# Thirteen warm-up matmuls on a preamble constant in place of ten on zeros that VectorE sets

**Trace summary.** The page is one execution under the profiler, slowest core; times in us unless marked ns, Lnnn a source line. Parts: engine busy times, 40 slices in busy tenths (PEclk is TensorE's granted clock), DMA queues, the critical chain, the costliest instruction groups (busy, mean ns, idle before and its releaser), DMA issues.

```text
span 56.9 us, 1846 instructions; the slowest of 8 cores (54.3 to 56.9 us)
## 1 busy us (share of the span) xinstructions
PE 51.1 (90%) x637; PEld 34.5 (61%) x637; DVE 43.7 (77%) x142; ACT 41.3 (72%) x87; POOL 38.6 (68%) x93
## 2 busy tenths in 40 slices
PE   1999699999999979988999999999999999999900
PEld 0341676999996747646456655564647658768400
DVE  3304482698998999999899999999999985167650
ACT  1943784188649299994967599699989999799200
POOL 4785000061499979827999985899929999678900
PEclk9999999999999999999999999999999999999999
DMA  0299930000000000000000000000000001000042
GB/s 0 71 254 251 301 123 0 0 0 0 0 0 12 0 12 0 0 0 6 0 0 12 0 0 0 0 0 12 0 0 0 0 12 41 5 0 12 0 92 46
DMA packets 2264, 1.79 MB, mean 32 GB/s; under 512 B 1232, under 2 KB 1872, under 8 KB 2256
## 3 DMA queue, kind: packets, MB, share of 16 engines
q1 hardware_dynamic: 1968, 1.46, 9.6%
q10 hardware_dynamic: 288, 0.23, 1.7%
HBM read 1.43 MB, written 0.26 MB: 30 GB/s over the span
## 4 chain that ended last, share of the span: by engine, by line
PE 71%; ACT 12%; DMA 8%; DVE 3%; issue 1%; SPq 1%; DVEq 0%; ACTq 0%
PE ps L1155 16%; PE ps L1083 11%; PE ps L1040 9%; PE ps L1134 8%; DMA xs<-x 8%; PE ps L1030 5%; PE ps L1004 3%; ACT qk L494 3%; PE ps L1073 2%; PE ps L1187 2%; ACT scaled L735 2%; PE ps L1118 2%; PE ps L1097 2%; ACT probs L757 2%; PE ps L1166 2%; PE ps L1056 2%
## 5 line engine op out<-in xcount | busy, mean ns | idle before, releaser
L888 DVE TENSOR_REDUCE block_max<-ps 128x2 f32<-128x512 f32 (+1 forms) x40 | 23.0, 631 | 0.3 <-PE ps L1083 0.2
L757 ACT ACTIVATE probs<-ps,exp_scale 128x1024 f32<-128x1024 f32 (+1 forms) x20 | 19.6, 1029 | 2.1 <-PE ps L1134 2.1
L1083 PE MATMUL ps<-qk 48*128 48x256 f16 (+1 forms) x80 | 12.6, 260 | 0.6 <-DVE block_max L888 0.3
L1155 PE MATMUL ps<-probs,v_sb 128*17 128x128 f32 (+1 forms) x216 | 9.8, 310 | 0.1
L1134 PE MATMUL ps<-qk 50*128 50x128 f16 (+1 forms) x108 | 7.5, 234 | 0.0
L1083 PEld LDWEIGHTS ps<-qk 48*128 48x128 f16 x80 | 5.3, 94 | 3.1 <-DVE block_max L888 1.4
L1155 PEld LDWEIGHTS ps<-probs,v_sb 128*17 128x17 f32 x216 | 5.0, 97 | 2.5 <-issue 0.6
L611 POOL TENSOR_TENSOR summed<-scaled,raised 128x256 f32<-128x256 f32 (+1 forms) x9 | 6.1, 701 | 0.2
L621 POOL TENSOR_TENSOR quantized<-summed,raised 128x256 bf16<-128x256 f32 (+1 forms) x9 | 6.1, 698 | 0.1
L579 POOL TENSOR_SCALAR xc<-xs,moments 128x256 f32<-128x256 f32 x4 | 1.9, 477 | 6.2 <-DVE moments L816 6.2
L1040 PE MATMUL ps<-wfold,xt_sb 128*128 128x192 f32 x32 | 5.5, 326 | 0.0
(11 more groups left out here) (137 smaller groups left out, 109.2 us busy)
## 6 DMA issues: line engine op xcount, KB each, us to landing
xs<-x SPq DMA_DIRECT2D x3, 256.0 KB, 4.9
xs<-x SPq DMA_DIRECT2D x2, 128.0 KB, 4.1
weights<-wqkv ACTq DMA_DIRECT2D x1, 192.0 KB, 4.4
out<-out_sb SPq DMA_DIRECT2D x3, 64.0 KB, 1.7
table_sb<-table SPq DMA_DIRECT2D x1, 112.0 KB, 5.0
w_sb<-wffn SPq DMA_DIRECT2D x1, 64.0 KB, 4.7
out<-out_sb ACTq DMA_DIRECT2D x1, 32.0 KB, 1.5
out<-out_sb SPq DMA_DIRECT2D x1, 32.0 KB, 1.6
```

The source lines that it names most:

```text
L757: nc.scalar.activation(probs[:, k % PR, :, 0:w].rearrange("p (g b) n -> p b g n", b=PAIR_HEADS), ps[:, low:high + 1:high - low, 0:PAIR_HEA ...
L888: nc.vector.tensor_reduce(block_max[:, i, bank_heads(b), u], words(e, PAIR_HEADS * n * P).rearrange("p (h n) -> p h n", h=PAIR_HEADS), axi ...
L1083: ins = nc.tensor.matmul(to[:, g * w:(g + 1) * w], qk[rows, i // CT, 1, g, q0:q0 + P], qk[rows, u, 0, g, 0:w], start=not has_diagonal, sto ...
L1155: ins = nc.tensor.matmul(ps[32 * h:32 * h + VC, O_BANK, at:at + n * P], v_sb[:, j + m, h, :], probs[:, k % PR, h, m * n * P:(m + 1) * n * ...
```

**Starting point.**

| | before |
|---|---|
| time, median of 3 runs | 56.89 us (56.86 to 56.92) |
| span of the profiled execution, slowest core (3) | 56.9 us |
| the other cores | 54.3 to 55.4 us |
| TensorE busy | 51.1 us (90%) |
| VectorE busy | 43.7 us (77%) |
| ScalarE busy | 41.3 us (72%) |
| GpSimd busy | 38.6 us (68%) |
| chain that ended last | PE 71%, ACT 12%, DMA 8% |

**Computes.**

```python
def reference(x, Wq, Wkv_down, Wk_up, Wv_up, weight):
    xn = _layernorm(x)
    q = (xn @ Wq)                      # 16 heads x 16
    c_kv = xn @ Wkv_down               # latent 64
    k, v = c_kv @ Wk_up, c_kv @ Wv_up
    # rotation on 12 dimensions of each head of q and k
    scores = einsum('bhqd,bhkd->bhqk', qf, kf) * 16 ** -0.5    # causal mask, softmax
    attn = einsum('bhqk,bhkd->bhqd', weights, v)
    # xb: blocks of 128; s = max|xb| / 448; q = (xb / s).astype(float8_e4m3fn); back: q * s
    ffn = quant_dequant(xn) @ quant_dequant(weight).T
    return x + attn + ffn
```

**Modification.** The `warm` step runs thirteen matmuls in place of ten, and their operands are the constant 1.0 in bfloat16 that the preamble sets, read as a broadcast, in place of `zeros_bf`. The wait for `zeros_set` moves from the head of TensorE's program to the first `hot` step. Beside that, `amax` gets one semaphore for each chunk and a form that GpSimd could run (no step of GpSimd's list uses it), and the first and last `pv` of a stage are found by their place in the list, not by their number; the lists of the other engines are not changed.

```diff
--- before.py
+++ after.py
@@ -124,7 +124,7 @@
 
 
 PE_STEPS = """
-    warm.10 fold xt.0 bound xt.1 norm xt.2 A.0 xt.3 A.1 A.2 A.3 turn.0 hot.7.t s.0.0.0 s.1.0.0 s.1.0.1 turn.1
+    warm.13 fold xt.0 bound xt.1 norm xt.2 A.0 xt.3 A.1 A.2 A.3 turn.0 hot.7.t s.0.0.0 s.1.0.0 s.1.0.1 turn.1
     s.0.0.1 s.3.0.0 s.3.0.1 hot.2.b turn.2 hot.1.t s.2.1.1 s.2.1.0 s.3.1.0 s.3.1.1 s.2.0.1 turn.3 shift.0
     s.2.0.0 unit s.4.0.0 t.0.0 t.0.1 s.4.0.1 s.5.2.1 s.4.2.1 pv.0.0 shift.1 s.4.1.0 wt s.5.2.0 t.1.0 s.5.0.0
     s.4.2.0 pv.0.1 s.4.1.1 s.5.0.1 t.1.1 xdt.0 s.5.1.0 t.1.2 s.5.1.1 ot.0 s.7.3.1 t.1.3 pv.1.0 pv.1.1 shift.2
@@ -201,8 +201,7 @@
     ffn_at = {e[1]: n for e, n in count(dve_steps, "ffn").items()}
     ffn_order = list(ffn_at)
     abs_at = {e[1]: n for e, n in count(act_steps, "abs").items()}
-    amax_at, unit_scale_at, qinv_at = ({e[1]: n for e, n in count(dve_steps, k).items()}
-                                       for k in ("amax", "scale", "qinv"))
+    unit_scale_at, qinv_at = ({e[1]: n for e, n in count(dve_steps, k).items()} for k in ("scale", "qinv"))
     quant_order = [e[1] for e in pool_steps if e[0] == "round"]
     out_order = [e[1] for e in steps(OUT_STEPS)]
 
@@ -316,8 +315,8 @@
         o_drained = [sem(f"o_drained{s}") for s in range(len(STAGES))]
         inv_ready, out_stored = map(sem, ("inv_ready", "out_stored"))
         out_ready = [sem(f"out_ready{s}") for s in range(len(STAGES))]
-        amax_ready, unit_ready, qinv_ready, abs_ready = map(
-            sem, ("amax_ready", "unit_ready", "qinv_ready", "abs_ready"))
+        unit_ready, qinv_ready, abs_ready = map(sem, ("unit_ready", "qinv_ready", "abs_ready"))
+        amax_ready = {c: sem(f"amax_ready_{c}") for c in quant_order}
         row_scales_ready = [sem(f"row_scales_ready{c}") for c in range(CHUNKS)]
         scaled_ready = {c: sem(f"scaled_ready_{c}") for c in quant_order}
         raised_ready = {c: sem(f"raised_ready_{c}") for c in quant_order}
@@ -396,8 +395,8 @@
             c = A_BANKS.index(O_BANK)
             rotated(eng, c)
 
-        def stage_last_pv(s):
-            return pv_at["pv", s, len(quads(s)) - 1]
+        def stage_pvs(s):
+            return [e for e in pe_steps if e[0] == "pv" and e[1] == s]
 
         def tiles_of_split(c, first):
             return split[:, c, first:first + CT * TILE_AT].rearrange("p (a m) -> p a m", a=CT)
@@ -440,6 +439,14 @@
             eng.wait_ge(abs_ready, abs_at[c] + 1)
             big = work_of(raised, c)
             tensor_scalar(big, big, MOST_RAISED, LEAST_RAISED, ALU.min, ALU.max).then_inc(raised_ready[c], 1)
+
+        def largest(eng, tensor_reduce, c):
+            if c == "w":
+                eng.wait_ge(wf_loaded, 16)
+            else:
+                eng.wait_ge(xc_ready[c], 1)
+            tensor_reduce(scales_of(amax, c), quant_source(c)[0], axis=AX.X, op=ALU.max,
+                          apply_absolute_value=True).then_inc(amax_ready[c], 1)
 
         def cosines(c):
             return by_cos[:, c, :, :, :] if ("sum", c) in pool_steps else projected_heads(c)
@@ -511,7 +518,7 @@
         def evict_sums(eng, copy, e):
             s = e[1]
             w = STAGES[s][1] * P
-            eng.wait_ge(pv_done, stage_last_pv(s) + 1)
+            eng.wait_ge(pv_done, pv_at[stage_pvs(s)[-1]] + 1)
             if s >= 2:
                 bank_full(eng, ("ot", s - 2))
             copy(o_sb[:, s % 2, 0:w], ps[:, O_BANK, 0:w]).then_inc(o_drained[s], 1)
@@ -637,6 +644,8 @@
                                             ALU.mult).then_inc(products_scales, 1)
                 elif e[0] == "rs":
                     scale_rows(pool, nc.gpsimd.tensor_tensor, e[1])
+                elif e[0] == "amax":
+                    largest(pool, nc.gpsimd.tensor_reduce, e[1])
                 elif e[0] == "join":
                     join_halves(pool, nc.gpsimd.tensor_tensor, e[1])
                 elif e[0] == "out":
@@ -930,16 +939,10 @@
                 elif e[0] == "out":
                     add_out(dve, nc.vector.tensor_tensor, e[1])
                 elif e[0] == "amax":
-                    c = e[1]
-                    if c == "w":
-                        dve.wait_ge(wf_loaded, 16)
-                    else:
-                        dve.wait_ge(xc_ready[c], 1)
-                    nc.vector.tensor_reduce(scales_of(amax, c), quant_source(c)[0], axis=AX.X, op=ALU.max,
-                                            apply_absolute_value=True).then_inc(amax_ready, 1)
+                    largest(dve, nc.vector.tensor_reduce, e[1])
                 elif e[0] == "scale":
                     c = e[1]
-                    dve.wait_ge(amax_ready, amax_at[c] + 1)
+                    dve.wait_ge(amax_ready[c], 1)
                     nc.vector.tensor_scalar(scales_of(unit_scale, c), scales_of(amax, c), 1.0 / FP8_MAX, None,
                                             ALU.mult).then_inc(unit_ready, 1)
                 elif e[0] == "qinv":
@@ -973,14 +976,14 @@
         @block.tensor
         def _(pe):
             early_waited = False
-            pe.wait_ge(zeros_set, 1)
+            zeros_waited = False
             for at_step, e in enumerate(pe_steps):
                 if e[0] == "warm":
 
-                    if len(e) > 2:
-                        pe.wait_ge(x_loaded[e[2]], 16)
+                    warm_rows = nc.const_aps.tensor(1.0, [P, P], BF16)
+                    warm_columns = nc.const_aps.tensor(1.0, [P, 512], BF16)
                     for _ in range(e[1]):
-                        nc.tensor.matmul(ps[:, O_BANK, :], zeros_bf[:, 0:P], zeros_bf[:, :], start=True, stop=True)
+                        nc.tensor.matmul(ps[:, O_BANK, :], warm_rows, warm_columns, start=True, stop=True)
                 elif e[0] == "hot":
 
 
@@ -993,6 +996,9 @@
                     else:
                         sums_bank_free(pe)
                         to = ps[:, O_BANK, CW:2 * CW]
+                    if not zeros_waited:
+                        pe.wait_ge(zeros_set, 1)
+                        zeros_waited = True
                     for _ in range(e[1]):
                         nc.tensor.matmul(to, zeros_bf[:, 0:P], zeros_bf[:, 0:CW], start=e[2] != "o", stop=True,
                                          skip_group_check=True)
@@ -1143,7 +1149,8 @@
                     k = pv_at[e]
                     drained(pe, ("t", s, q))
                     pe.wait_ge(v_ready[j // CT], 1)
-                    if q == 0:
+                    first, last = stage_pvs(s)[0] == e, stage_pvs(s)[-1] == e
+                    if first:
                         if s:
                             pe.wait_ge(o_drained[s - 1], 1)
                         else:
@@ -1154,8 +1161,8 @@
                         for h in range(HG):
                             ins = nc.tensor.matmul(ps[32 * h:32 * h + VC, O_BANK, at:at + n * P], v_sb[:, j + m, h, :],
                                                    probs[:, k % PR, h, m * n * P:(m + 1) * n * P],
-                                                   start=(q == 0 and m == 0),
-                                                   stop=(q == len(quads(s)) - 1 and m == blocks - 1),
+                                                   start=(first and m == 0),
+                                                   stop=(last and m == blocks - 1),
                                                    skip_group_check=True)
                     ins.then_inc(pv_done, 1)
                 elif e[0] == "ot":
```

**After the run.** The kernel needs nearly the same time, 0.4% more.

The changed kernel takes 57.14 us (median of 20 runs, 56.86 to 60.94); the kernel before took 56.86 us in 20 runs beside it. The ratio is 1.004, with a 95% interval of 1.0024 to 1.0056: slower by 0.1 to 0.3 us, where 55.6 us was forecast. The ratio leaves out runs in which a core or a die was held at a lower clock or ended far behind the others, and that has to be known here, because the profiled execution of the kernel before turns out to be one of that sort. Of the 20 runs of the changed kernel three took over 57.5 us (58.14, 58.75 and 60.94), of the 20 of the kernel before one did (59.18).

The account below looks back on a forecast made before the run. The slowest core, core 3 at 56.9 us, was taken to bound the run through TensorE's nearly unbroken chain. 56.9 - 1.6 + 0.15 = 55.4, plus 0.2 for matmuls still slow, gave 55.6 us, range 55.1 to 56.4.

Parts of the forecast that it names:

- the 1.6 us that were taken off the time: Core 3, head of the kernel: slow clock level until about 10.4 us costs some 1.6 us, which the change gives back.
- TensorE starts at about 0.85 us: Start of the warm-up: without the wait for VectorE's zeros (set by 1.13 us), TensorE begins at about 0.85 us.
- thirteen matmuls close the gap ahead of the fold: Warm-up to fold: thirteen matmuls, if all slow at 0.43 us, end at 6.4 us, closing core 3's 0.59 us gap.
- the clock is then up on every core: Head of the kernel: unbroken work from 0.85 us should lift every core's clock well before 10.4 us.
- the fold is delayed by up to 0.2 us on core 3: Fold behind the warm-up: closing the gap delays it by up to 0.2 us; the sum for core 3 adds 0.15.
- the rest of the kernel is as before: Rest of the diff, a semaphore for each amax and the pv bookkeeping: claimed to leave the order as it is.
- The stated way to the other side: Clock rise not tied to the gap: a core stays slow until 10 us, fold later, 57.0 us; chance of slower 0.07.

**Why the prediction was wrong.**

**The outcome.** 55.6 us was forecast, 57.14 measured, 0.4% slower than before. The main cause of the miss: the forecast took the profiled execution for the usual one. Its slowest core had a span of 56.9 us, and that looked like the measured 56.89; the step that failed is the 1.6 us that were taken off the time because this one core would give them back. The time of a run is the span of its slowest core plus 1.7 to 1.9 us, in all 110 runs that list both (56.86 us with 55.1 for the changed kernel). A span of 56.9 thus belongs to a run of 58.6 to 58.8 us: three runs of the kernel before, or of that kernel with only the bookkeeping of the diff (the semaphores of amax, the places of the first and last pv), had a slowest core of 56.9 us, and they took 58.73 to 58.82. In the usual run of the kernel before, the slowest core has 54.7 to 55.6 us, and there is no core with 1.6 us to give back. The agreement of 56.9 with 56.89 was chance, and the other seven cores (54.3 to 55.4 us) were the usual case.

**That TensorE starts at about 0.85 us, without the wait for the zeros:** right, 0.78 us.

**That thirteen matmuls close the gap ahead of the fold (the first real matmuls, which wait for VectorE's centring of the weights) and the clock is then up on every core:** right in the profiled execution. All eight cores ran the fold in 0.81 to 0.92 us, and the span of core 3 went from 56.9 to 55.0. Both traced late cores show the gap and then a fold at the lower level (gaps of 0.59 and 0.86 us, fold 1.65 us). The counts of late cores point the same way, but do not settle it: with ten matmuls from 0.78 us (gaps of up to 1.8 us) five of six runs had a core far behind, median 59.32 us; with ten from 1.19 us on the same chip ten of 31 (58.6 to 60.5 us); with thirteen from 1.19 us none of six; but with sixteen from 0.78 us two of six (59.14 and 61.48 us), where no gap is left in the one trace. And a gap does not make every core late: cores with gaps of 0.70, 1.38 and 1.80 us ran the fold in 0.92 us. The page "TensorE: Matmul & The Clock Gate" of the Trainium skill, section "What's actually happening", says that the window by which the clock is set runs freely and does not restart with the kernel. The traces agree: the thirteen matmuls took from 4.38 us on one core to 5.67 on another in one execution of one program. So the change most likely spares the kernel some rare late cores, which a median does not see; in its own runs this is not shown, as four of its 32 took over 57.5 us, all four with cores at a lower mean granted clock (0.81 to 0.96), against one of 37 of the kernel before beside them.

**That the fold is delayed by up to 0.2 us on core 3:** the size was measured against late weights (6.18 us). Where they come early they are centred at 5.21 us, and the warm-up ends at 5.3 to 6.3. On the slowest core after the change the fold waited 1.07 us behind it. With ten matmuls on zeros such a core, with early weights and a slow warm-up (five of them in two traces), starts the fold at 5.43 us, but at the lower level for a part of it (1.21 to 1.42 us in place of 0.81), and reaches the first projection matmul at 8.79 to 9.00 us; with thirteen it reaches it at 9.20 to 9.25. So the extra matmuls cost this core 0.2 to 0.5 us. The slowest of the eight cores is before the change often another one: in the traced run with the bookkeeping alone it had its weights at 5.95 us and its first projection matmul at 9.55. On the chip where few weights came late the estimate for it is 9.27 us in a usual run (55.0 less the stretch of 45.73 behind it), against 9.25 in the changed kernel there. The head gained nothing there; the changed kernel was not run on the chip on which weights often came late. That the end of the warm-up sets the fold is shown by thirteen matmuls started at 1.19 us: fold at 6.71, time 57.43 us, ratio 1.0065 (1.0039 to 1.0091); and by sixteen from 0.78 us: fold at 7.00 us, time 58.40 us.

**That the rest of the kernel is as before:** wrong by a little, about as much as the sign hangs on. From the first projection matmul to the end the kernel before took 45.71 to 45.84 us on its eight cores, the changed one 45.77 to 46.19. On one chip the usual runs of both give for the slowest core 55.01 before (two runs of 57.4 us left out) and 55.13 after, and outside the span 1.82 and 1.86 us; together that is 0.17 us (57.03 against 56.82 by the medians, ratio 1.0029). How much of it is the head and how much the rest is not shown, as the kernel before was not traced there. The diff beside the warm-up is not the cause: with that part alone, and the old warm-up, the ratio was 1.0003 (0.9969 to 1.0037).

**Where the later stretch gets longer.** Seven of the eight cores of the changed kernel lose 0.09 us in one place, at the first matmul of a masked step of the second scores pass, 32.3 us after the first projection matmul. No core of the kernel before does; of eight cores each none does with thirteen matmuls on zeros, one with the bookkeeping alone, and four with ten matmuls on the constant. Core 7 before, whose first projection matmul is at 9.37 us, and below it core 5 after, with 9.24:

```profile
41.45 0.27 PE L1083 MATMUL ps<-qk 48*128 48x128 f16 x2
41.66 0.27 PE L1118 MATMUL ps<-early_both,ident_swap 64*128 64x256 bf16 x1
```
```profile
41.29 0.27 PE L1089 MATMUL ps<-qk 48*128 48x128 f16 x2
41.60 0.27 PE L1124 MATMUL ps<-early_both,ident_swap 64*128 64x256 bf16 x1
```

From the first of these lines to the second it is 0.21 us before and 0.31 after. The cores that take longer mostly have another thing in common, the moment when a packet of 16 KB of instructions is fetched. Over all cores of the nine traces but the four that fell to the lower level, the stretch was 45.71 to 45.86 us (median 45.75) where the packet came 34.6 to 35.2 us after the first projection matmul, and 45.72 to 45.99 us (median 45.83) where it came at 34.1 to 34.3. But the 0.09 us are lost at 32.3 us, ahead of the packet (34.1 us on core 5 after), so the packet is not their cause; an earlier packet only goes with them. What holds TensorE in that place stays open.

Where the packet came at 36.5 to 37.0 us, beside the output store, the stretch was 46.13 to 46.69 us: core 6 of the changed kernel (46.19 us) and all eight cores with sixteen matmuls. There the loss of 0.4 to 0.9 us lies behind the packet, in one step of the sums with the values, in the middle of which TensorE stood for up to 0.58 us. With sixteen matmuls, but six fewer between projection and scores, the cores at full clock had the packet at 34.1 to 34.6 us and a stretch of 45.82 to 45.99. "Runtime: NRT & Kernel Launch" of the Trainium skill, section "Instruction fetch mechanics", has instructions stream in blocks of 16 KiB, at a cost "mostly hidden"; the traces agree with the block, and with sixteen matmuls up to 0.9 us went with it. That TensorE waits for this packet is the likely reading and not shown: the traced packet ends 0.8 us before the stand. What picks the moment of the fetch stays open too: cores of one program differ, and with the later instructions put back to their old places by three fewer matmuls it came at 34.1 to 34.2 us on all cores at full clock.

**The stated way to the other side** (the clock's rise not tied to the gap, 57.0 us) named nearly the right time by a wrong mechanism: all eight cores were at the higher level by the fold, and nothing like the 1.6 us of a slow core was left in the usual run, before or after.

**What to carry to other kernels.**

Before a profile is used as the base of a sum, hold the span of its slowest core against the measured time less what lies outside the span, and against the other cores: a core 1.5 us behind seven others is an event, and removing it can help the tail of the runs, not their median. Warm-up matmuls cost nothing only as long as they end before the data come. Look at that arrival on all cores and on more than one chip (5.21 us on most cores here, and up to 6.4 on some), since each matmul beyond it holds back the chain on the core whose clock rises last. Matmuls that only keep the clock up in the middle of a kernel are not spare: with three fewer of them the kernel took 8 us longer.

**What the runs showed of the hardware.**

- With three matmuls of 256 columns fewer at 14.6 us (four in place of seven, 0.3 us of work; TensorE was then idle for 0.44 us) one or two cores fell to the lower level in every run: 65.12 us in place of 57.03. On the traced one the granted clock was 0.50 from about 18.5 to 42.4 us, with TensorE busy in all of that stretch; the others had mean clocks of 0.808 to 0.812.
- The same fall came once in twelve runs of the changed kernel as it is (65.96 us, one core at 0.814).
- In the first 5 us of the kernel the granted clock reads 1.00 while 512 columns take 0.43 us, the 1.2 GHz level; there the level is seen in the durations alone.
- The output store of 64 KB took 1.7 us from issue to landing where the instruction packet came ahead of it, and 2.5 to 3.0 us on cores where the packet came beside it.
